# Four of 32 gathered records per chunk picked by TensorE with one-hot matmuls, and FFN blocks of 512 tokens, in a GNN and graph-gated expert kernel

**Trace summary.** How to read it: one execution, slowest core, us unless ns; L and a number is a source line. 1 busy time by engine, 2 the same in 40 slices (tenths; PEclk the granted TensorE clock), 3 DMA queues, 4 the chain that set the end, 5 groups by cost and what they waited for, 6 DMA issues and landing times.

```text
span 2553.4 us, 23241 instructions
## 1 busy us (share of the span) xinstructions
PE 1434.2 (56%) x6355; PEld 1021.6 (40%) x6355; DVE 1172.2 (46%) x3147; ACT 349.6 (14%) x531; POOL 1778.3 (70%) x1963
## 2 busy tenths in 40 slices
PE   4432443343544443333686999999957878776000
PEld 3332333332544443333453656565634545444000
DVE  7576566657889884322353221212122121211398
ACT  2100000000000000000241332323222221212000
POOL 1488777777777777777357777777777777777530
PEclk7755665566666665555898999999978989888555
DMA  8231111112222221121133222222222212222665
GB/s 212 61 89 44 48 48 46 48 46 55 55 52 54 60 52 44 49 51 50 45 81 107 51 45 51 51 45 51 45 51 45 51 22 45 51 45 51 197 233 207
DMA packets 144748, 174.50 MB, mean 68 GB/s; under 512 B 61167, under 2 KB 113657, under 8 KB 144564
## 3 DMA queue, kind: packets, MB, share of 16 engines
q0 software_dynamic: 55424, 65.19, 13.4%
q1 hardware_dynamic: 76327, 76.53, 9.6%
q10 hardware_dynamic: 12940, 32.09, 3.7%
HBM read 114.90 MB, written 59.31 MB: 68 GB/s over the span
## 4 chain that ended last, share of the span: by engine, by line
POOL 37%; issue 29%; PE 16%; DVE 13%; DVEq 1%; DMA 1%; SPq 1%; ACT 1%; POOLq 0%; ACTq 0%
POOL big_h L517 29%; PE ps L779 9%; POOL ring L461 6%; DVE big_x L1545 2%; DVE big_t L1128 2%; DVE ring L1055 2%; PE ps L795 2%; DVE big_t L1129 1%; PE ps L841 1%; PE ps L746 1%; PE ps L842 1%; PE ps L858 1%; DVE big_t L1122 1%; DVEq L1060 1%; DVE big_t L1114 1%
## 5 line engine op out<-in xcount | busy, mean ns | idle before, releaser
L461 POOL DMA_INDIRECT ring<-hp_tab,g_idx x832 | 839.7, 1009 | 246.8 <-issue 231.4
L517 POOL DMA_INDIRECT big_h<-src_tab,f_idx x800 | 766.1, 958 | 239.7 <-issue 236.2
L779 PE MATMUL ps<-ring 128*128 128x128 f32 x1664 | 383.2, 424 | 703.6 <-issue 506.1
L779 PEld LDWEIGHTS ps<-ring 128*128 128x128 f32 x1664 | 358.1, 327 | 724.8 <-issue 683.7
L896 PE MATMUL ps<-big_t,big_x 128*128 (+1 forms) x896 | 384.4, 586 | 144.4 <-ACT big_x L645 125.0
L908 PE MATMUL ps<-big_x 128*112 128x256 f32 x1792 | 440.5, 389 | 10.1 <-ACT big_x L645 10.1
L1377 DVE TENSOR_TENSOR big_h<-big_h 128x128 f32<-128x128 f32 x25 | 7.3, 292 | 796.7 <-DMA big_h<-src_tab,f_idx 796.7
L908 PEld LDWEIGHTS ps<-big_x 128*112 128x112 f32 x1792 | 304.2, 177 | 104.5 <-issue 21.4
L896 PEld LDWEIGHTS ps<-big_t,big_x 128*128 128x128 f32 x896 | 179.8, 206 | 317.0 <-issue 222.0
L1055 DVE TENSOR_SCALAR ring<-iota_row,g_cols 128x128 f32<-128x128 f32 x832 | 226.4, 366 | 6.5 <-PE ps L746 3.4
L602 ACT ACTIVATE hp_sb<-big_h 128x896 f32 (+1 forms) x7 | 6.7, 954 | 1170.8 <-DVE scrap L1287 1145.4
(11 more groups left out here) (288 smaller groups left out, 1143.0 us busy)
## 6 DMA issues: line engine op xcount, KB each, us to landing
y_tab<-ring ACTq DMA_DIRECT2D x14, 1792.0 KB, 7.7
big_t<-y_tab SPq DMA_DIRECT2D x9, 2048.0 KB, 10.0
ring<-hp_tab,g_idx POOLq DMA_INDIRECT x832
big_h<-src_tab,f_idx POOLq DMA_INDIRECT x800
rec_tab<-big_h SPq DMA_DIRECT2D x25, 384.0 KB
big_x<-x SPq DMA_DIRECT2D x7, 896.0 KB, 11.7
x_tab<-big_x SPq DMA_DIRECT2D x7, 896.0 KB, 4.8
big_x<-x_tab SPq DMA_DIRECT2D x1, 6272.0 KB, 22.5
```

The costliest lines, as they stand in the source:

```text
L461: pool.indirect_dma_start(out=g_ring[:, s, j, :], out_offset=None, in_=hp_tab, in_offset=bass.IndirectOffsetOnAxis(ap=g_idx[:, h, s * ET + ...
L517: pool.indirect_dma_start(out=rec_in[:, s, j, :], out_offset=None, in_=src_tab, in_offset=bass.IndirectOffsetOnAxis(ap=f_idx[:, s, j:j + 1 ...
L779: mm = nc.tensor.matmul(ps[:, s, 0:P], g_ring[:, s, j, :], oh_ring[:, s, j, :], start=(j == 0), stop=(j == ET - 1))
```

**Timings so far.**

- time, median of 3 runs: 2558.01 us (2557.78 to 2558.08)
- the profiled execution: 2555.53 us, span 2553.4 us
- granted TensorE clock, mean over the span: 0.743
- busy: PE, PEld, DVE, ACT, POOL: 1434.2, 1021.6, 1172.2, 349.6, 1778.3 us
- chain that ended last, largest line: POOL L517, 29% of the span
- chain, engines: POOL 37%, issue 29%, PE 16%, DVE 13%

**Task.**

```python
x = x + gnn(layernorm(x), edge_weight, ..., src, dst)     # 6250 nodes x 256, 106250 edges
x = x + ffn(layernorm(x)[None], ..., edge_index)[0]       # 131072 edges, 4 experts
...
# ffn: a graph attention gate over the edges, then a top-2 mixture of experts
h = (x_flat @ W_gat).reshape(M, HEADS, NUM_EXPERTS)       # 4 heads x 4 features
a_src = (h * att_src).sum(-1)
e = leaky_relu(a_src[src] + a_dst[dst], 0.2)
ee = exp(e - segment_max(e, dst)[dst])
alpha = ee / (segment_sum(ee, dst)[dst] + 1e-16)
agg = segment_sum(h[src] * alpha[:, :, None], dst).reshape(M, 16) + b_gat
scores = layernorm(agg, ln_gamma, ln_beta).reshape(M, HEADS, NUM_EXPERTS).mean(1)
topk_s, topk_i = top_k(scores, 2); w = softmax(topk_s)
for ei in range(4):
    g = where(topk_i == ei, w, 0.0).sum(-1)
    out = out + g[..., None] * (gelu(x @ W1[ei] + b1[ei]) @ W2[ei] + b2[ei])   # 256 -> 512 -> 256
```

**Modification.** In each of the 25 chunks, POOL gathers 28 columns and not 32. The records of the other four columns are picked by TensorE from a table that stays in SBUF: the features of all 6272 nodes as three bf16 parts whose sum is the float32 value. A source row is split as ((hi x 7) + v) x 128 + partition, with 7 tiles to a group. TensorE spreads the row numbers of 4 x 128 edges over all partitions (`spread_rows`), VectorE compares them with the partitions' numbers for each of 7 values of v (`row_one_hots`), TensorE multiplies these one-hots with the table's parts (`pick_rows`, 4 x 7 x 3 matmuls, each 128x128 by 128x112, accumulating in PSUM), and VectorE keeps the group that a mask selects and computes the record's logits from the features (`keep_rows_of`). The row numbers are prepared once, in the first half (`picks`). For the PSUM banks that this takes, the second matmul of an expert has one pair of banks in place of two. The FFN goes in 12 blocks of 512 tokens and one of 128, so its second matmul has 128 tokens and not 112; ScalarE does two chunks' exponentials in each block.

```diff
-MB = 448
+MB = 512
 NMB = NP // MB
-MQ = 112
-QB = MB // MQ
-AHEAD = 4
+QB = MB // P
+MLAST = NP - NMB * MB
+RC = 25
+RQ = 4
+PC = CH - RQ
+NR = RC * RQ
+RB = 7
+RN = RB * HK
...
+            def gather_chunk(c, s, n):
                 pool.tensor_copy(f_idx[:, s, :], s_src[:, bass.ds(c * CH, CH)]).then_inc(fidx_cp, 1)
                 pool.wait_ge(fidx_cp, c + 1)
                 apart(pool)
-                for j in range(CH):
+                for j in range(n):
...
+            def gather_if(c, s, n):
+                with pool.If(chunks > c):
+                    pool.wait_ge(in_free, c - 1)
+                    gather_chunk(c, s, n)
+
+            with pool.Fori(1, RC // 2) as i:
                 for s in range(2):
-                    with pool.If(chunks > 2 * i + s):
-                        pool.wait_ge(in_free, 2 * i + s - 1)
-                        gather_chunk(2 * i + s, s)
+                    gather_if(2 * i + s, s, PC)
+            gather_if(RC - 1, 0, PC)
+            gather_if(RC, 1, CH)
+            with pool.Fori(RC // 2 + 1, NCH // 2) as i:
+                for s in range(2):
+                    gather_if(2 * i + s, s, CH)
...
+            def experts(b, chunk_at, after_n):
 
                 for e in range(NE):
                     if e in chunk_at:
-                        with act.If(chunks > chunk_at[e]):
-                            exps(chunk_at[e])
+                        exps_if(chunk_at[e])
                     if e < NE - 1:
-                        hidden(b, e + 1)
-                    elif not end:
-                        hidden(b + 1, 0)
+                        hidden(b, e + 1, MB)
+                    else:
+                        hidden(b + 1, 0, after_n)
                     if e == 0:
                         after(act, y_st, 16 * b)
                     act.wait_ge(dn_mm, ((b * NE) + e + 1) * QB)
                     for h in range(2):
                         nc.scalar.activation(y_sb[:, 2 * h:2 * h + 2, e, :],
-                                             ps[0:MQ, 4 + 2 * (e % 2) + h, :].rearrange("p (q d) -> p q d", q=2),
+                                             ps[:, 4 + h, :].rearrange("p (q d) -> p q d", q=2),
                                              ACT.Copy).then_inc(y_ev, 1)
...
+            hidden(0, 0, MB)
+            experts(0, {3: 0}, MB)
+            with act.Fori(1, NMB - 1) as b:
+                experts(b, {1: 2 * b - 1, 3: 2 * b}, MB)
+            experts(NMB - 1, {1: 2 * NMB - 3, 3: 2 * NMB - 2}, MLAST)
+            last_experts({1: 2 * NMB - 1, 3: 2 * NMB})
+            with act.Fori(RC, NCH) as c:
+                exps_if(c)
...
+            def spread_rows(c):
+
+                for j in range(RQ):
+                    row = ident_bf[0:NR, bass.ds(c * RQ + j, 1)].broadcast_to([NR, P])
+                    nc.tensor.matmul(ps[:, 6, j * P:(j + 1) * P], row, lowT[0:NR, :], start=True, stop=False)
+                    mm = nc.tensor.matmul(ps[:, 6, j * P:(j + 1) * P], row, blockT[0:NR, :], start=False, stop=True)
+                mm.then_inc(spread_mm, 1)
+
+            def pick_rows(c):
+
+                pe.wait_ge(oh_q, c + 1)
+                for j in range(RQ):
+                    for v in range(RB):
+                        for part in range(3):
+                            mm = nc.tensor.matmul(ps[:, 7, j * RN:(j + 1) * RN], row_oh[:, v, j * P:(j + 1) * P],
+                                                  table[:, part].rearrange("p (g v) h k -> p v g (h k)", v=RB)[:, v],
+                                                  start=(v == 0 and part == 0), stop=(v == RB - 1 and part == 2))
+                mm.then_inc(pick_mm, 1)
+
+            def up(b, e, first, n):
 
                 for f in range(FB):
                     if not first:
                         pe.wait_ge(gelu_done, (b * NE + e) * FB + f + 1 - FB)
                     for k in range(KD):
-                        mm = nc.tensor.matmul(ps[:, f, 0:MB], w1m[:, e, k, f * P:(f + 1) * P],
-                                              xn2T[:, k, bass.ds(b * MB, MB)], start=(k == 0), stop=(k == KD - 1))
+                        mm = nc.tensor.matmul(ps[:, f, 0:n], w1m[:, e, k, f * P:(f + 1) * P],
+                                              xn2T[:, k, bass.ds(b * MB, n)], start=(k == 0), stop=(k == KD - 1))
                     mm.then_inc(up_mm, 1)
 
-            def down(b, e, first):
+            def down(b, e, tiles, first):
 
                 pe.wait_ge(gelu_done, (b * NE + e + 1) * FB)
                 if not first:
-                    pe.wait_ge(y_ev, (b * NE + e - 1) * 2)
-                for q in range(QB):
-                    at = ps[0:MQ, 4 + 2 * (e % 2) + q // 2, (q % 2) * D:(q % 2 + 1) * D]
+                    pe.wait_ge(y_ev, (b * NE + e) * 2 if tiles > 1 else NMB * NE * 2 + e)
+                for q in range(tiles):
+                    at = ps[:, 4 + q // 2, (q % 2) * D:(q % 2 + 1) * D]
                     for f in range(FB):
-                        nc.tensor.matmul(at, hid[:, e % 2, f, q * MQ:(q + 1) * MQ], w2m[:, e, f, :],
+                        nc.tensor.matmul(at, hid[:, e % 2, f, q * P:(q + 1) * P], w2m[:, e, f, :],
                                          start=(f == 0), stop=False)
                     nc.tensor.matmul(at, ones_bf[:, :], b2_parts[:, e, :], start=False, stop=True).then_inc(dn_mm, 1)
 
-            def experts(b, end):
+            def experts(b, first, after_n):
                 for e in range(NE):
                     if e < NE - 1:
-                        up(b, e + 1, False)
-                    elif not end:
-                        up(b + 1, 0, False)
-                    down(b, e, isinstance(b, int) and b == 0 and e < 2)
-
-            up(0, 0, True)
-            experts(0, False)
+                        up(b, e + 1, False, MB)
+                    else:
+                        up(b + 1, 0, False, after_n)
+                    if e % 2 == 0:
+                        pick_rows(2 * b + e // 2)
+                        spread_rows(2 * b + e // 2 + 1)
+                    down(b, e, QB, first and e == 0)
+
+            spread_rows(0)
+            up(0, 0, True, MB)
+            experts(0, True, MB)
             with pe.Fori(1, NMB - 1) as b:
-                experts(b, False)
-            experts(NMB - 1, True)
-
-            pe.wait_ge(y_ev, 2 * NMB * NE)
+                experts(b, False, MB)
+            experts(NMB - 1, False, MLAST)
+            for e in range(NE):
+                if e < NE - 1:
+                    up(NMB, e + 1, False, MLAST)
+                if e == 0:
+                    pick_rows(RC - 1)
+                down(NMB, e, MLAST // P, False)
...
+            def picks():
+
+                rows = s_src[:, :].rearrange("p (c t) -> p c t", t=CH)[:, 0:RC, PC:CH]
+                tile_i, low_i, hi_i = [i.rearrange("p (c j) -> p c j", j=RQ) for i in pick_i]
+                tile_f, low_f, block_f, part_f = [f.rearrange("p (c j) -> p c j", j=RQ) for f in pick_f]
+                hi = pick_hi[:, :].rearrange("p (c j) -> p c j", j=RQ)
+                step(V.tensor_scalar(tile_i, rows, 7, None, ALU.logical_shift_right),
+                     V.tensor_scalar(low_i, rows, P - 1, None, ALU.bitwise_and))
+                step(V.tensor_copy(tile_f, tile_i), V.tensor_copy(low_f, low_i))
+                step(V.tensor_scalar(part_f, tile_f, 9363.0, None, ALU.mult))
+                step(V.tensor_copy(hi_i, part_f))
+                step(V.tensor_scalar(hi_i, hi_i, 16, None, ALU.logical_shift_right))
+                step(V.tensor_copy(hi, hi_i))
+                step(V.scalar_tensor_tensor(out=block_f, in0=hi, scalar=-float(RB), in1=tile_f, op0=ALU.mult, op1=ALU.add))
+                V.tensor_scalar(block_f, block_f, float(P), None, ALU.mult).then_inc(pick_rdy, 1)
+                dve.wait_ge(pick_tp, 1)
+                step(V.tensor_copy(lowT[0:NR, :], ps[0:NR, 2, 0:P]), V.tensor_copy(blockT[0:NR, :], ps[0:NR, 2, P:2 * P]))
...
-            dve.wait_ge(x2_out, 16 * NG)
+            feats = tab[:, :, HEADS:RW].rearrange("p t (h k) -> p t h k", k=5)[:, :, :, 0:NE]
+            step(V.tensor_copy(table[:, 0], feats),
+                 V.tensor_tensor(pick_mask, bc(iota_row[:, 0:RB].unsqueeze(1), [P, NR, RB]),
+                                 bc(pick_hi[:, :].unsqueeze(2), [P, NR, RB]), ALU.is_equal),
+                 V.memset(rec_in[:, :, PC:CH, HEADS:RW].rearrange("p s t (h k) -> p s t h k", k=5)[:, :, :, :, NE], 1.0))
+            step(V.tensor_tensor(table_rest, feats, table[:, 0], ALU.subtract))
+            step(V.tensor_copy(table[:, 1], table_rest))
+            step(V.tensor_tensor(table_rest, table_rest, table[:, 1], ALU.subtract))
+            step(V.tensor_copy(table[:, 2], table_rest))
+
+            def row_one_hots(c):
+
+                dve.wait_ge(spread_mm, c + 1)
+                for v in range(RB):
```

(184 more changed lines are left out.)

**Estimate beforehand.** The prediction took POOL's gathers (1006 us) as the bound before and TensorE after: FFN 762 plus picking 177 makes 939 us, 67 us less, so 2558 - 67 = 2491 us, 8 times in 10 between 2445 and 2555 us.

**After the run.** Faster: a run takes 4.3% less time than it did.

The changed kernel takes 2447.44 us (median, 2446.49 to 2449.71), the kernel before beside it 2558.05 us: ratio 0.9568, 95% interval 0.9551 to 0.9584, 110.6 us less. That is the forecast direction, and near the fast end of the range (2445 to 2555 us); 2491 us had been named.

The account below looks back on a forecast made before the run.

Parts of the forecast that it names:

- POOL bounds the stage before: Between gating table and gate scans, POOL's 800 record gathers set the pace: 1.257 us each, 40.2 us a chunk, 1006 us.
- Dropping the gathers is worth 126 us: On POOL, 4 of 32 gathers fewer in each of 25 chunks: 100 x 1.257 = 126 us off, leaving 880 us.
- The FFN itself takes 762 us: On TensorE, FFN work falls from 820 to 762 us, as the second matmul and bias fall by an eighth in number.
- A pick costs 77 ns, so 177 us in all with the spreading: On TensorE, 84 matmuls a chunk at 77 ns take 6.5 us, plus 0.6 us for spreading row numbers: 177 us in all.
- the group starts gave something back: The histogram's 44 ns per matmul hold its groups' starts, which gives back as much as waits for one-hots cost.
- waits for one-hots: TensorE's waits for VectorE's one-hots cost some of the 67 us gain; no separate size was given.
- TensorE becomes the bound, 37.6 us a chunk and 939 us: With FFN and picks, TensorE needs 939 us against POOL's 880, 37.6 us a chunk: 67 us under 1006.
- A serial loop through one-hots, pick and scan: Slower case: one loop through four engines makes a chunk 42 us, not 40.2; 45 us more, 2603 us; slower has chance 0.12.
- The 512-token blocks: In the FFN, second matmuls and their biases fall by an eighth in number, so TensorE's 820 us becomes 762 us.

**Why the prediction was right in direction and 44 us too slow.**

The kernel is 110.6 us faster, 0.9568 of the time before (0.9551 to 0.9584), because POOL issues 100 record gathers fewer; the picks and the larger blocks gain nothing by themselves. With the gathers put back to 32 a chunk, and all picking and the 512-token blocks left in, it took 2563.3 us, 1.0008 of the time before (0.9998 to 1.0017).

- **POOL bounds the stage before.** Right: VectorE waited 796.7 us for gathers there, and what follows the last gather's landing took 177.7 us before and 176.8 us after.
- **Dropping the gathers is worth 126 us.** The mechanism holds, the size a little less. The record gathers of the kernel before and of the changed kernel (least, median and longest ns, first and last start in us):

```profile
L517 POOL DMA_INDIRECT big_h<-src_tab,f_idx x800: 938/944/1961, 1356.8 to 2373.5; - x160
```

```profile
L539 POOL DMA_INDIRECT big_h<-src_tab,f_idx x700: 938/944/2859, 1362.4 to 2265.8; - x175
```

Their stage is 113.3 us shorter (903.4 in place of 1016.7 us) and starts 5.6 us later. An undisturbed chunk fell from about 40.5 to 35.43 us, some 126 us over 25 chunks; the 13 us between went into moments in which POOL stood still or was held up, told below: 9 us into six pauses, the rest into slower instructions.
- **The FFN itself takes 762 us.** Right: a chunk's half block is 35.44 less 4.13 us of picks less 0.45 us of spreading, 30.9 us, so 756 us for 12.25 blocks.
- **A pick costs 77 ns, so 177 us in all with the spreading.** This term failed. 84 picks took 4.13 us, 49 ns each, so picks and spreading come to 4.58 us a chunk, 115 us in all. I had taken 44 ns, the busy time per matmul of a histogram in the first half (1024 bf16 matmuls of 64 columns), and scaled it by columns. That time held two things that count for little or nothing in the picks: the length of a group's first matmul, 0.19 us at least, and a low clock in part of the groups. Two windows of the histogram alone in the kernel before, with two groups of 16 in each (us, busy us and count of PE and PEld, granted clock, DMA share, GB/s):

```profile
641.00:643.80 2.80, 1.65 (x32) 1.68 (x32) 0.62 0.21 50
756.00:757.50 1.50, 1.10 (x32) 1.07 (x32) 1.00 0.20 49
```

At clock 1.00 the 1.10 us less one length of 0.19 us leave 29 ns between neighbours; scaled by columns that is 51 ns, near the 49 that the picks took at 1.00. I did say that the group starts gave something back, but set it off against waits for one-hots, and those were 2.9 us in all.
- **TensorE becomes the bound, 37.6 us a chunk and 939 us.** False, by the term above: its FFN, picks and spreading come to 756 + 115 = 871 us, and POOL needs 903. With 115 us for picking, the forecast's own sum gives TensorE 877 us and POOL 880, so 2558 - 126 = 2432 us; what POOL lost in between and its later start make up the 15 us to 2447. With two thirds of the picks left out the time was 2448.4 us, unchanged, and VectorE waited 411 us for gathers. TensorE is near, though: with 24 columns gathered in place of 28 and all picks, only 20 us were gained, and POOL waited 113 us for buffers; with 24 columns and a third of the picks the time was 2362.1 us.
- **A serial loop through one-hots, pick and scan as the way to be slower.** It did not form: TensorE picks a chunk ahead of the scan, and its pace from pick to pick was an even 35.44 us.
- **The 512-token blocks.** I counted them as 58 us off TensorE. With 448-token blocks and the same two chunks a block, the kernel took 2504.6 us, but not by a longer chunk: the gathers ended at the same time, and 1.5 blocks were left over behind them, for which the work after the last scan waited 49.9 us. In this schedule 57 of the 110.6 us hang on the block size. It matters here because 25 chunks at two a block are 12.5 blocks, and 12.25 is what the FFN has. A schedule that fits 25 chunks into 14 smaller blocks was not tried.

The Trainium skill ("TensorE: Matmul & The Clock Gate", section "Back-to-back issue gap") gives two figures: about 81 ns for each pair in a stream of weight loads and matmuls of 128 columns, and N/2.4 + 2.5 ns for an isolated gap at the higher clock. An estimate by the second is 49.2 ns for 112 columns, and the trace agrees with 49 ns. By the first, taken over to 112 columns as an estimate, 84 picks would have made 6.8 us a chunk, near the 6.5 that I had; the trace does not bear it out with 4.13 us, although every pick loads new weights.

**What to carry to other kernels.**

When work moves from a bounding engine to one with slack, the gain ends where the second becomes the bound; price its new work at the clock it will have, from the gap between neighbouring instructions and not from a short group's busy time divided by its count. Two engines that are nearly level show as a chain of waits through either one; cutting each alone and then both tells which bounds and how far the other is behind. And work that shares a schedule with the bound must also end with it: what is left over behind the last chunk is paid in full.

**What the runs showed of the hardware.**

A stream of bf16 matmuls with 128x128 weights, each loading its own, ran at 49 ns for 112 columns at granted clock 1.00, the 2.4 GHz level: the weight load (99 ns as recorded) does not show in the pace. From the changed kernel's page:

```profile
L947 PEld LDWEIGHTS ps<-big_h 128*128 128x128 bf16 x2100 | 107.2, 99 | 16.8 <-issue 13.7
```

POOL's gathers, 0.94 us each, were held up beside long scans of VectorE. From the changed kernel's timeline of POOL, and that of VectorE below it:

```profile
1396.16 2.64 POOL L539 DMA_INDIRECT big_h<-src_tab,f_idx  x1 [0.30 <-issue]
1398.80 1.43 POOL L535 COPY f_idx<-s_src 128x32 int32<-128x32 int32 x1
1400.31 2.09 POOL L325 TENSOR_TENSOR scrap<-ones 128x1 f32<-128x1 f32 x1
1402.55 2.86 POOL L539 DMA_INDIRECT big_h<-src_tab,f_idx  x1
```

```profile
1395.75 8.85 DVE L1499 TENSOR_TENSOR_SCAN big_h<-big_h 128x1024 f32<-128x1024 f32 x4
```

Four POOL instructions took 9.0 us where the same four take 0.99 + 0.22 + 0.19 + 0.94 us elsewhere, about 6.7 us lost. In the traces of all seven kernels here, every gather of 1.8 us or more falls into these four scans; in the kernel before, five gathers lost 4.3 us there. The Trainium skill ("SBUF — State Buffer", section "Who interferes with whom") describes VectorE and GpSimd sharing a port pair, so that one blocks the other, and says that a VectorE instruction with two SBUF inputs contends with GpSimd's reads; it does not name scans. The scans here have two SBUF inputs, and the trace agrees as far as these times fall together; no run left the scans out, so the cause is not shown.

POOL also paused between two gathers, six times in the changed kernel and not once in the kernel before, at intervals of about four chunks:

```profile
1511.27 0.99 POOL L539 DMA_INDIRECT big_h<-src_tab,f_idx  x1 [0.28 <-issue]
1514.47 0.94 POOL L539 DMA_INDIRECT big_h<-src_tab,f_idx  x1 [2.21 <-issue]
```

They are 1.5 to 2.2 us long, always after the first gather of a chunk, 9 us in all over the usual 0.3. The runs with 28 gathers a chunk have six each, also with a third of the picks (3.4 us at most) and with 448-token blocks (2.2 us); those with 24 and with 32 have none (longest wait for issue 0.3 us). So they go with the number of gathers in POOL's program and not with TensorE's load, though with 24 POOL waits for a buffer ahead of the chunks, which could hide one. Four of the six lie between 1516 and 2160 us, where the queues that bring instructions moved nothing, so those four were not waits for code. Their cause was not tried, and stays open.
